# Softmax sums and their reciprocals moved by DMA instead of TensorE in a decoder layer

**Trace summary.** The page is one execution under the profiler, slowest core; times in us unless marked ns, Lnnn a source line. Parts: engine busy times, 40 slices in busy tenths (PEclk is TensorE's granted clock), DMA queues, the critical chain, the costliest instruction groups (busy, mean ns, idle before and its releaser), DMA issues.

```text
span 1438.4 us, 18652 instructions
## 1 busy us (share of the span) xinstructions
PE 1151.8 (80%) x5674; PEld 644.5 (45%) x5675; DVE 904.5 (63%) x1414; ACT 683.8 (48%) x1190; POOL 594.8 (41%) x334
## 2 busy tenths in 40 slices
PE   5755278787778887877999999999940999999990
PEld 2211033243243343342343544444530999999980
DVE  4888799989989989936766667665040332223225
ACT  2555356546545646613566465575520334343422
POOL 1111699979987988922204022000027111111112
PEclk9887599999998999996999999999975999999995
DMA  5700211200300300036433243110492111111105
GB/s 174 194 1 1 79 58 36 82 15 1 117 0 15 117 0 15 0 111 199 141 95 122 74 125 115 52 45 1 182 337 96 40 37 37 37 37 37 37 22 179
DMA packets 65921, 110.05 MB, mean 77 GB/s; under 512 B 7970, under 2 KB 48866, under 8 KB 63554
## 3 DMA queue, kind: packets, MB, share of 16 engines
q1 hardware_dynamic: 60602, 98.01, 21.1%
q0 software_dynamic: 3408, 9.33, 1.8%
q10 hardware_dynamic: 1856, 2.03, 0.4%
HBM read 80.06 MB, written 31.58 MB: 78 GB/s over the span
## 4 chain that ended last, share of the span: by engine, by line
PE 52%; POOL 13%; issue 12%; DVE 9%; ACT 1%; DMA 1%; ACTq 0%; POOLq 0%; DVEq 0%; SPq 0%
PE bank L1018 10%; PE bank L1029 9%; POOL arena L1326 9%; PE bank L840 5%; PE bank L853 4%; PE bank L828 4%; PE bank L842 4%; PE bank L747 4%; DVE arena L1498 2%; POOL sorted_x L1401 2%; PE bank L795 2%; PE bank L811 2%; DVE arena L1540 2%; PE bank L867 1%; POOL arena L1319 1%
## 5 line engine op out<-in xcount | busy, mean ns | idle before, releaser
L1326 POOL TENSOR_TENSOR arena<-arena 128x1024 f32<-128x1024 f32 x128 | 297.3, 2354 | 2.5 <-POOL arena L1319 2.2
L1498 DVE TENSOR_TENSOR_SCAN arena<-bank,arena 128x1024 f32<-128x1024 f32 x128 | 290.3, 2277 | 9.0 <-ACT bank L1138 8.6
L1576 DVE CUSTOM_DVE_ANT_0 arena<-bank,arena 128x512 bf16<-128x512 f32 x256 | 174.5, 690 | 127.1 <-PE bank L828 124.5
L747 PE MATMUL bank<-arena,cst 128*128 128x512 f32 x512 | 251.7, 626 | 2.3 <-DVE arena L1522 1.9
L1138 ACT ACTIVATE bank<-arena 128x511 f32 (+1 forms) x256 | 166.0, 681 | 145.9 <-DVE arena L1498 145.6
L1185 ACT ACTIVATE arena<-bank 128x512 f32<-128x512 f32 x256 | 152.2, 598 | 141.0 <-PE bank L842 138.6
L1256 ACT ACTIVATE arena<-bank,arena 128x128 f32<-128x128 f32 x312 | 89.3, 370 | 179.2 <-PE bank L1018 179.2
L723 PE MATMUL bank<-arena,onehot 96*128 (+1 forms) x256 | 82.6, 406 | 110.2 <-DVE arena L1540 97.1
L1407 POOL DMA_INDIRECT results<-arena,place_of x39 | 53.7, 1378 | 238.6 <-DVE arena L1767 238.6
L747 PEld LDWEIGHTS bank<-arena,cst 128*128 128x128 f32 x512 | 101.6, 200 | 105.0 <-issue 85.8
L1018 PE MATMUL bank<-arena 128*128 128x128 f32 x1248 | 147.8, 277 | 0.2 <-DVE arena L1761 0.2
(11 more groups left out here) (181 smaller groups left out, 1519.8 us busy)
## 6 DMA issues: line engine op xcount, KB each, us to landing
arena<-b_rows SPq DMA_DIRECT2D x16, 1024.0 KB, 4.8
arena<-in_we SPq DMA_DIRECT2D x16, 1024.0 KB, 12.8
arena<-oper SPq DMA_DIRECT2D x31, 448.0 KB, 5.1
oper<-arena SPq DMA_DIRECT2D x84, 128.0 KB, 1.8
arena<-sorted_x SPq DMA_DIRECT2D x39, 128.5 KB
arena<-in_mask SPq DMA_DIRECT2D x4, 1024.0 KB, 6.4
arena<-in_maskT SPq DMA_DIRECT2D x4, 1024.0 KB, 5.4
arena<-results SPq DMA_DIRECT2D x8, 512.0 KB, 7.5
```

The source lines that it names most:

```text
L747: last = nc.tensor.matmul(ybank, ident, hs[:, u % RH, j, :], start=q == 0 and j == 0, stop=q == NQ - 1 and j == QN - 1)
L1326: nc.gpsimd.tensor_tensor(hs[:, u % RH], dx[:, c % 2:c % 2 + 1, :].broadcast_to([P, QN, L]), Ball[:, q * QN:(q + 1) * QN, :], ALU.mult).th ...
L1498: nc.vector.tensor_tensor_scan(h, banks[:, u % RA * QN * L:(u % RA + 1) * QN * L], h, 0.0, ALU.mult, ALU.add).then_inc(scan_done, 1)
L1576: nc.vector.tensor_tensor_reduce(junk[:, m % 2, :], bank[m % 2][:, :], mq[:, k // G % 2, t, :], -1.0, 3e38, ALU.add, ALU.min, negm[:, k % ...
```

**Starting point.**

- time, median of 3 runs: 1438.81 us (1438.67 to 1445.4)
- the profiled execution: 1440.19 us, span 1438.4 us
- TensorE matmuls busy: 1151.8 us (80%)
- VectorE busy: 904.5 us (63%)
- ScalarE busy: 683.8 us (48%)
- GpSimd busy: 594.8 us (41%)

**Computes.**

```python
scores = jnp.einsum('bhqd,bhkd->bhqk', Q, K) * scale
scores = scores + bias
scores = jnp.where(mask[:, None, :, :] == 0, -jnp.inf, scores)
m = jnp.max(scores, axis=-1, keepdims=True)
e = jnp.exp(scores - m)
attn = e / (1.0 + jnp.sum(e, axis=-1, keepdims=True))
out = jnp.einsum('bhqk,bhkd->bhqd', attn, V)
```

**Change tried.** In steps 0 to 14, four DMAs issued by ScalarE spread the sums from `osum` to 128 partitions, VectorE takes the reciprocals in place, one DMA stores them to DRAM (`inv_rows`), and four DMAs load them back, each head's row broadcast to its 32 partitions (`inv`). The reciprocals move from tile 5 to tile 6 and the multiplication from tile 9 to tile 15. The last step goes by TensorE as before. Two semaphores are merged into others, and the waits of `maxima` are put on another signal.

```diff
@@ placement
         rinv = place([2, TT * HG])
+        inv = place([L])
         on1 = place([G, L])
+        inv_rows = nc.dram_tensor("inv_rows", (2, HG, L), F32).ap()
@@ TensorE
                 pe.wait_ge(mrow_done, k + 1)
                 if j < 2:
-                    past(pe, on_done, k - 1)
+                    past(pe, q2_done, HG * (k - 1) + j + 3)
...
             def sums_across(k):
 
                 pe.wait_ge(os_done, k + 1)
-                pe.wait_ge(q2_done, HG * min(k + 2, STEPS))
-                past(pe, on_done, k)
+                pe.wait_ge(q2_done, HG * STEPS)
...
-                    if n == 4 and k:
-                        sums_across(k - 1)
-                    if n == 7 and k:
-                        inverses_back(k - 1)
@@ ScalarE
+            def spread_sums(k):
+
+                act.wait_ge(os_done, k + 1)
+                past(act, st_inv, 16 * (k - 1))
+                for j in range(HG):
+                    act.dma_start(rinv[HP * j:HP * (j + 1), k % 2, :],
+                                  osum[HP * j + HD:HP * j + HD + 1, k % 2, :].rearrange("o (p i) -> o p i", p=HP)).then_inc(ld_sums, 16)
+
+            def store_inverses(k):
+                act.wait_ge(rinv_done, k + 1)
+                past(act, ld_inv, 16 * HG * (k - 1))
+                act.dma_start(inv_rows[k % 2].rearrange("j (p i) -> (j p) i", p=HP), rinv[:, k % 2, :]).then_inc(st_inv, 16)
+
+            def load_inverses(k):
+                act.wait_ge(st_inv, 16 * (k + 1))
+                past(act, on_done, k)
+                for j in range(HG):
+                    act.dma_start(inv[HP * j:HP * (j + 1), :],
+                                  inv_rows[k % 2, j:j + 1].broadcast_to([HP, L])).then_inc(ld_inv, 16)
...
                     if n == 2 and k:
                         sums(k - 1)
+                        spread_sums(k - 1)
+                    if n == 8 and k:
+                        store_inverses(k - 1)
+                    if n == 11 and k:
+                        load_inverses(k - 1)
@@ VectorE
             def inverses(k):
-                dve.wait_ge(sum_mm, k + 1)
-                nc.vector.reciprocal(rinv[:, k % 2, :], bank[5][:, 0:TT * HG]).then_inc(rinv_done, 1)
+                if k == STEPS - 1:
+                    dve.wait_ge(back_mm, 1)
+                    dve.wait_ge(st_inv, 16 * (STEPS - 1))
+                    nc.vector.reciprocal(rinv[:, k % 2, :], bank[5][:, 0:TT * HG]).then_inc(rinv_done, 1)
+                else:
+                    dve.wait_ge(ld_sums, 16 * HG * (k + 1))
+                    nc.vector.reciprocal(rinv[:, k % 2, :], rinv[:, k % 2, :]).then_inc(rinv_done, 1)
 
             def normalise(k):
-                dve.wait_ge(inv_mm, k + 1)
+                if k == STEPS - 1:
+                    dve.wait_ge(back_mm, 2)
+                else:
+                    dve.wait_ge(ld_inv, 16 * HG * (k + 1))
                 past(dve, op2_mm, TT * (k // G - 1))
-                nc.vector.tensor_tensor(on[k // G % 2][:, k % G, :], bank[5][:, :], osum[:, k % 2, :], ALU.mult).then_inc(on_done, 1)
+                nc.vector.tensor_tensor(on[k // G % 2][:, k % G, :], bank[5][:, :] if k == STEPS - 1 else inv,
+                                        osum[:, k % 2, :], ALU.mult).then_inc(on_done, 1)
...
-                    if n == 5 and k:
+                    if n == 6 and k:
                         inverses(k - 1)
...
-                    if n == 9 and k:
+                    if n == 15 and k:
                         normalise(k - 1)
```

More of the change, by code:

```diff
@@ L321, in decoder_kernel @@
             "p (k t d) -> p k t d", k=TOP, t=NT)
-        ld_const, ld_x, ld_mw, ld_in, ld_x0, ld_small = (
-            sem(n) for n in ("ld_const", "ld_x", "ld_mw", "ld_in", "ld_x0", "ld_small"))
-        a_exp, a_ready, xi_pad, set0 = sem("a_exp"), sem("a_ready"), sem("xi_pad"), sem("set0")
+        ld_const, ld_x, ld_mw, ld_in, ld_small = (
+            sem(n) for n in ("ld_const", "ld_x", "ld_mw", "ld_in", "ld_small"))
+        a_ready, xi_pad, set0 = sem("a_ready"), sem("xi_pad"), sem("set0")
         xi_mm, xi_out, conv_st, conv_done, xc_done = (sem(n) for n in ("xi_mm", "xi_out", "conv_st", "conv_done", "xc_done"))
@@ L346, in decoder_kernel @@
             sem(n) for n in ("s1_mm", "max_done", "mrow_st", "mrow_done", "m_mm", "q2_done"))
-        s2_mm, ex_done, av_done, os_done, sum_mm, rinv_done, inv_mm, on_done = (
-            sem(n) for n in ("s2_mm", "ex_done", "av_done", "os_done", "sum_mm", "rinv_done", "inv_mm", "on_done"))
+        s2_mm, ex_done, av_done, os_done, back_mm, rinv_done, on_done = (
+            sem(n) for n in ("s2_mm", "ex_done", "av_done", "os_done", "back_mm", "rinv_done", "on_done"))
         st_op = [[sem(f"st_op{b}_{c}") for c in range(DC)] for b in range(2)]
@@ L366, in decoder_kernel @@
         id_done = sem("id_done")
+        ld_sums, st_inv, ld_inv = sem("ld_sums"), sem("st_inv"), sem("ld_inv")
         mix_st, mix_done, zero_set = sem("mix_st"), sem("mix_done"), sem("zero_set")
@@ L474, in _ @@
             sp.dma_start(in_w, a["in_wT"].rearrange("(c p) e -> p c e", p=P)).then_inc(ld_in, 16)
-            sp.dma_start(xT[:, 0], a["xT"].rearrange("(c p) (b t) -> b p c t", p=P, b=B)[0]).then_inc(ld_x0, 16)
+            sp.dma_start(xT[:, 0], a["xT"].rearrange("(c p) (b t) -> b p c t", p=P, b=B)[0]).then_inc(ld_in, 16)
             sp.dma_start(mamba_small, a["mamba_small"]).then_inc(ld_small, 16)
@@ L666, in _ @@
         def _(pe):
-            pe.wait_ge(ld_in, 16)
-            pe.wait_ge(ld_x0, 16)
+            pe.wait_ge(ld_in, 32)
             def inner_rows(b):
@@ L878, in sums_across @@
                                             start=True, stop=True)
-                last.then_inc(sum_mm, 1)
+                last.then_inc(back_mm, 1)
             def inverses_back(k):
@@ L888, in inverses_back @@
                                                 rinv[:, k % 2, at:at + 1].broadcast_to([P, HP]), ident, start=True, stop=True)
-                last.then_inc(inv_mm, 1)
+                last.then_inc(back_mm, 1)
             def do_piece(k, place, part):
@@ L1054, in _ @@
             act.wait_ge(ld_small, 16)
-            nc.scalar.activation(A_neg, A_neg, ACT.Exp).then_inc(a_exp, 1)
-            act.wait_ge(a_exp, 1)
+            nc.scalar.activation(A_neg, A_neg, ACT.Exp).then_inc(a_ready, 1)
+            act.wait_ge(a_ready, 1)
             nc.scalar.activation(A_neg, A_neg, ACT.Copy, scale=-1.0).then_inc(a_ready, 1)
@@ L1107, in _ @@
             logarithm(B - 1)
-            act.wait_ge(a_ready, 1)
+            act.wait_ge(a_ready, 2)
             act.wait_ge(delta_done, SEED + B)
```

**Estimate beforehand.** It took TensorE to bound the attention stage: 27 us removed less 15 x 1.2 us of stalls from ScalarE's issues leaves 9 us, 1438.8 - 9 = 1430 us. It predicted 1429 us, 8 times in 10 between 1414 and 1444.

**Outcome.** Slower: a run takes 1.3% more time than it did.

The changed kernel takes 1457.0 us (median of 5 runs, 1455.91 to 1464.81) against 1438.81 us before: a ratio of 1.0129, 95% interval 1.0108 to 1.0149. It is slower by 18 us. The execution that was profiled was the longest of the five, 1464.81 us at a mean granted clock of 0.902 against 0.907 to 0.912 in the other four, so its differences come out up to 8 us larger than those of the medians, and the lower clock is probably part of that.

The account below looks back on a forecast made before the run.

Parts of the forecast that it names:

- TensorE bounds the stage: Attention stage: the chain of waits runs through TensorE's matmuls; taking 1.80 us out of 15 steps removes 27 us.
- steps with few projections gain least: Attention steps with few projections: TensorE has no slack there to hide the stalls, so they gain least; no size given.
- ScalarE's queue gives part of it back: Nine DMA issues on ScalarE's queue in each of 15 steps stall TensorE, 1.2 us a step.
- the one behind the sums: Four issues behind the copy of the sums hold back the next exponential by about 1.7 us; 0.7 us stall per step.
- The one before the crowded tiles: Four loads of the inverses right before tiles 12 to 15, where ScalarE also copies maxima: about 0.5 us more.
- The length of an issue: On ScalarE's queue: 0.49 to 0.63 us each from earlier issues, 0.4 us in the best case; nine about 4 to 5 us.
- The landing: At each hand-over of the sums and inverses, DMA latency has 4 us or more and seldom shows.
- The strongest way to the other side: Issues hold ScalarE 0.6 us each and landings are missed: 37 us come back against 27, 1449 us; no separate chance.
- Any slowdown: Whole kernel: slower, chance 0.17, against 0.53 for faster by over 0.5% and 0.30 for within 0.5%.
- The multiplication moved to tile 15 costs little: On VectorE in the attention stage: the moved multiplication costs little; no size given.

**Why the prediction was wrong.**

It forecast 1429 us (1414 to 1444), a gain of 9 us; the kernel took 1457.0 us, a loss of 18 us (ratio 1.0129, 1.0108 to 1.0149).

**The main cause.** Four DMA issues stand in a row on ScalarE's queue, right behind the copy of the softmax sums that they wait for. Together they take 2.44 to 2.6 us in every step, during which no exponential starts; TensorE is two score tiles ahead at most and runs dry. It waited there for 26.8 us over the 15 steps, out of 42.4 us of idle time in the attention stage (4.4 us before the change), and the lower clock behind its longer waits, here and at other places, made the matmuls that were left 15.3 us longer. Issuing the same four DMAs one to a tile brought the time from 1457.0 to 1432.2 us, and merging them into one DMA to 1433.1 us. With the four loads of the reciprocals merged too, the time was 1422.0 us, faster than before the change. The nine issues alone, with all of TensorE's work kept, cost 36 us (1475.2 us).

**TensorE bounds the stage, and 27 us of its work (the matmuls that spread the sums and bring the reciprocals back) leave the path: right.** With three DMA issues a step instead of nine TensorE's busy time in the stage was 25.5 us less than before (291.7 against 317.2 us). That steps with few projections gain least was right too: only four of the 15 steps got shorter, by 0.4 to 0.6 us, all with output projections between their tiles; the others got longer by 0.3 to 6.8 us.

**ScalarE's queue gives part of it back: right in kind, wrong in size.** This is the step that failed. The prediction put what the nine issues cost TensorE at 1.2 us a step: 0.7 us behind the copy of the sums and 0.5 us before the crowded tiles 12 to 15. In the profiled execution, which took 1464.81 us, it was (38.0 + 15.3) / 15 = 3.6 us a step, 38.0 us of added idle time and 15.3 us of longer matmuls; by the medians it was (27 + 18.2) / 15 = 3.0 us. The term that was too small by most is the one behind the sums: 26.8 / 15 = 1.8 us instead of 0.7. The one before the crowded tiles was about right: merging the four loads into one gained 3.6 / 15 = 0.24 us a step by itself, and 11.2 / 15 = 0.75 us with the spreading issues merged too. Three things were mis-sized:

- The length of an issue. Its own reading of earlier issues was 0.49 to 0.63 us, yet the sum went on with 0.4 us "in the best case" and 1.7 us for four. The four took 0.51 to 0.77 us each (median 0.61), and 2.44 to 2.6 us together. The row was at hand; the discount had no ground. All nine came to about 4.5 us a step, within the 4 to 5 us that was forecast.
- The clock. It was left out. Behind nine of the twelve waits of 1.85 to 2.91 us the granted clock fell to the lower of its two levels, 1.2 GHz; behind the seven waits of 1.18 to 1.22 us it did not. Over the 15 steps its mean went from 1.00 to 0.95, and the remaining matmuls took 15.3 us longer, more than half of what was saved. This is the execution with the lowest clock of the five, so in the others it was probably less. Two lines of the changed kernel's timeline show a matmul behind a wait (in brackets) for the exponential of L1182: the first runs slowly (0.61 us), the second does not (0.39 us):

```profile
729.01 0.61 PE L842 MATMUL bank<-arena 111*128 111x512 bf16 x1 [2.42 <-ACT arena L1182]
...
879.57 0.39 PE L842 MATMUL bank<-arena 111*128 111x512 bf16 x1 [1.22 <-ACT arena L1182]
```

  In the chain of waits the same matmuls then stand 0.43 us apart instead of 0.22 us, as in these lines of the changed kernel's chain (start us, us, what), before and after the clock is back:

```profile
871.38 0.43 PE bank L830
871.80 1.11 PE bank L797 x2
872.91 0.22 PE bank L842
```

  The Trainium skill, page "TensorE: Matmul & The Clock Gate", section "Wait — 56ns, not 53.3ns?", gives 426.7 ns and 215.7 ns from start to start for 512 columns at the two levels; the trace agrees (0.43 and 0.22 us). Its section "What's actually happening" says that activity releases the throttle; this trace agrees in that the clock falls behind idle stretches (nine of the twelve longer waits) and comes back in the busy ones after them.
- The landing. That each hand-over has 4 us or more to land in, and that it seldom shows, held in most steps, but in two the store of the reciprocals was issued 0.7 us behind a 1 MB mask load on the other queue, and took 6.05 and 6.65 us to land instead of the median 1.7 us. ScalarE's queue waits for it before the four loads, so TensorE waited too, for 2.27 and 2.83 us. No run moved the mask load or the store, so that the load is the reason is read from their places alone. The second of these steps is shown, first the mask load on SyncE's queue, then the chain of waits with the landing of the store and the first of the four loads (start us, us, what):

```profile
857.47 0.47 SPq L559 DMA_DIRECT2D arena<-in_mask  x1
```

```profile
858.19 6.65 DMA inv_rows<-arena
864.86 0.31 ACTq L1207
```

**The strongest way to the other side** (issues of 0.6 us, and landings missed too, 2.5 us back a step) was priced at 1449 us. Its issues came about in every step and its missed landings in two, and the clock made it dearer, 1457.0 us. Any slowdown was given a chance of 0.17, when the trace already showed issues of 0.49 to 0.63 us.

**The multiplication moved to tile 15 costs little: right** as far as the traces go; VectorE's busy time in the stage did not grow (195.5 against 197.3 us). That the moved tiles cost nothing at all was not tried alone.

**The rest of the gain.** With three issues a step the stage was 14.8 us shorter, not 27: TensorE's idle time there is 15.0 us against 4.4 us before. Of the 10.6 us more, 3.3 us are waits behind the one spreading issue that is left, 3.0 us are waits (1.06 and 1.90 us) in the two steps with the late store, about 2 us are gaps where matmul records are missing, and 1.8 us are waits for VectorE, 2.49 us instead of 1.61 in each of two steps. These last do not come from the issues. A cast of the mask on VectorE, which takes 0.43 us in the tile before, lasted until 0.28 us after the end of a 7.08 us GpSimd instruction in both kernels, and TensorE waited for the row maximum behind it. The timeline of the kernel with three issues:

```profile
773.17 7.08 POOL L1365 TENSOR_SCALAR arena<-arena 128x2048 bf16<-128x2048 int32 x1
776.39 4.14 DVE L1587 CAST arena<-arena 128x512 bf16<-128x512 f32 x1
781.19 0.39 PE L830 MATMUL bank<-arena 111*128 111x512 bf16 x1 [2.49 <-DVE arena L1594]
```

The kernel before:

```profile
776.01 7.08 POOL L1347 TENSOR_SCALAR arena<-arena 128x2048 bf16<-128x2048 int32 x1
780.11 3.26 DVE L1569 CAST arena<-arena 128x512 bf16<-128x512 f32 x1
784.03 0.39 PE L828 MATMUL bank<-arena 111*128 111x512 bf16 x1 [1.61 <-DVE arena L1576]
```

At this place TensorE's work that was taken out turned into waiting. No run changed the cast or the GpSimd instruction, so what holds the cast is read from their ends alone.

**What to carry to other kernels.**

- Price a DMA not only by its landing but by what its issue takes from the engine that issues it: count the issues, take their length from the queue's rows, and compare a bunch of them with how far the waiting engine is ahead. Where the access pattern allows, move the bytes with one DMA; where not, place the issues one behind each instruction that keeps the engine busy.
- An engine that is busy for little more than half of a stage (ScalarE here: 188.7 of 347.9 us) can still become the bound, if the time is taken in one piece. And when TensorE is made to wait, a lower clock after the wait can add to the price (15.3 us to 38.0 us of idle time here).

**What the runs showed of the hardware that was not expected.**

- What an issue from ScalarE's queue took hardly went by the bytes: by the median 0.61 us for 2 KB spread over 32 partitions and 0.54 us for 8 KB over 128; 0.44 us for a 64 KB broadcast load and 0.55 us for one of 256 KB. The Trainium skill, page "DMA: Bandwidth & Descriptors", section "Issuing engines are not separate DMA queues", calls the time to initiate a DMA "usually small relative to the DMA itself". Here it is a third of it: 0.61 us of issue to 1.8 us from issue to landing.
- An issue ran beside an instruction that the same engine was computing (0.52 us within a 0.60 us exponential), but with the queue just behind a wait for that engine's own result, four issues in a row left the engine idle for 2.5 us.
- A VectorE cast of 128 x 512 elements, 0.43 us by itself, lasted 3.25 to 4.14 us beside a 7.08 us GpSimd instruction, in the kernel before, the changed one and the one with three issues, and ended 0.28 or 0.29 us after it each time.
